# Helical attention in a fused two-layer kernel: rotations from one stacked operand, with a new order of work and one value tile per unit

## The diff under test

The host's arrays stay the same. The strips of `dots`, in which a head has 8 rows of 32, are now repeated in rows 8 to 23. From one `dots` result ScalarE, GpSimd and VectorE build one operand, `stack`: rows 0 to 7 and 16 to 23 hold the high part and rows 8 to 15 the low part, with constant rows for the bias. The rotation's weights hold the high part in the first two and the low part in the third, so that one matmul for each parity makes what four did. The weights are gathered by small transfers early in the kernel (GpSimd clears the place first). `project` and the staging of the bias go. The second half's values are made one tile per unit, and the order of the loop over u changes on TensorE, ScalarE, GpSimd and VectorE.

```diff
-        dot_q, dot_k = (lambda u: aslot(8 + u % 2)), (lambda u, k: aslot(10 + 2 * k + u % 2))
+        dot_q, dot_k = (lambda u: aslot(8 + u % 3)), (lambda u, k: aslot(11 + 3 * k + u % 3))
+        stack = lambda u, w: rslot(22 + 2 * w + u % 2)
+        by_parity = lambda v: v.rearrange("p (m c) -> p c m", c=2)
+        two_rows = lambda v: v.rearrange("p (c m) -> p c m", c=2)
...
+            sp.wait_ge(h_zero, 1)
+            for s in range(4):
+                for rep in range(3):
+                    r = T * s + HD * rep
+                    sp.dma_start(hc[r:r + HD, 0:8], ...).then_inc(qk_loaded, 16)
+            for s in range(4):
+                j, k = s // 2, s % 2
+                for g in range(4):
+                    for rep in range(3):
+                        sp.dma_start(blocks(mat[r:r + HD, a:a + w])[:, 2 * pr:2 * pr + 2, to], raw[...]).then_inc(strips_loaded, 16)
+                    sp.dma_start(blocks(mat[T * s + 24:T * s + 26, a:a + w])[...], bias[...]).then_inc(strips_loaded, 16)
             for k, (w, cols, n) in enumerate(((d["w0"], W0C, NE0), (d["w1"], W1C, NE1 // 2))):
...
@@ TensorE @@
             def rotate(u, w, j):
-                h, g = HEL[u]
-                n, pr = 4 * u + 2 * w + j, 2 * g + j
+                n = 4 * u + 2 * w + j
+                if j == 0:
+                    pe.wait_ge((h_qs, h_dk)[w], u + 1)
...
                 for c in range(2):
-                    bias, one = hel_bias(2 * pr + c)
-                    o = bank[2 + n % 4][:, c * 256:(c + 1) * 256]
-                    pe.matmul(o, bias, one, start=True, stop=False)
-                    last = mm3(o, whel(wh, 2 * pr + c), whel(wl, 2 * pr + c), qe_h(h, w)[:, cols], qe_l(h, w)[:, cols],
-                               False, True)
+                    for par in range(2):
+                        last = pe.matmul(bank[2 + n % 4][:, c * 256:(c + 1) * 256], whel(4 * (u % 4) + 2 * j + c, par),
+                                         stack(u, w)[:, par * 256:(par + 1) * 256], start=par == 0, stop=par == 1)
                 last.then_inc(h_hel, 1)
...
+            for t in range(HT):
+                values(t, blk(bank[6], t))
+            pe.wait_ge(h_w, 1)
+            for w in range(2):
+                dots(0, w)
             for u in range(len(HEL) + 2):
+                if u + 1 < len(HEL):
+                    dots(u + 1, 0)
                 if u < len(HEL):
                     for w in range(2):
-                        dots(u, w)
-                    for w in range(2):
...
                         for j in range(2):
                             rotate(u, w, j)
+                if 1 <= u <= len(HEL):
+                    score(u - 1, 0)
+                if u + 1 < len(HEL):
+                    dots(u + 1, 1)
+                if u == 7:
+                    project_out(0)
+                if u >= 2:
                     turn_weights(u - 2)
                 if 1 <= u <= len(HEL):
+                    score(u - 1, 1)
...
                 if 2 <= u <= 5:
                     pe.wait_ge(h_ets, u - 1)
+                    values(HT + u - 2, blk(bank[0], u - 2))
+                if u >= 2:
+                    weigh_values(u - 2)
@@ ScalarE: project goes, new are @@
+            def query(u):
+                g = u % 4
+                act.wait_ge(h_d, 2 * u + 1)
+                if u >= 3:
+                    act.wait_ge(h_s, 2 * u - 4)
+                act.activation(dot_q(u), bank[0], ACT.Identity, bias=q_bias(g))
+                act.activation(two_rows(stack(u, 0)), by_parity(bank[0]), ACT.Identity, bias=q_bias_lo(g), scale=m_second)\
+                    .then_inc(h_dq, 1)
+
+            def key(u):
+                g = u % 4
+                act.wait_ge(h_d, 2 * u + 2)
+                act.activation(dot_k(u, 0), bank[1], ACT.Identity, bias=k_bias_even(g), scale=m_even)
+                act.activation(two_rows(stack(u, 1)), by_parity(bank[1]), ACT.Identity, bias=k_bias_lo(g), scale=m_second)\
+                    .then_inc(h_hk, 1)
...
             for u in range(len(HEL) + 2):   # order: query(u + 1), squares(2u), squares(2u + 1), Exp of u - 2,
                                             # extract(u - 1, 0), key(u + 1), copy of turned weights u - 2,
                                             # inverse(2u), inverse(2u + 1), extract(u - 1, 1)
@@ GpSimd @@
+            def stack_q(u):
+                pool.wait_ge(h_dq, u + 1)
+                s = two_rows(stack(u, 0))
+                pool.tensor_tensor(s, by_parity(dot_q(u)), s.bitcast(F32), ALU.subtract).then_inc(h_qs, 1)
+            stack_q(0)
+            for u in range(len(HEL)):
+                add_squares(2 * u)
+                if u + 1 < len(HEL):
+                    stack_q(u + 1)
+                add_squares(2 * u + 1)
@@ VectorE: stage_bias, split_qk and mask_dot go, new is @@
+            def keys(u):
+                dve.wait_ge(h_hk, u + 1)
+                if u >= 3:
+                    dve.wait_ge(h_s, 2 * u - 4)
+                dve.tensor_scalar(dot_k(u, 1), bank[1], k_bias(u % 4), m_odd, ALU.add, ALU.mult)
+                s = two_rows(stack(u, 1))
+                dve.scalar_tensor_tensor(s, by_parity(bank[1]), k_bias(u % 4), s.bitcast(F32), ALU.add, ALU.subtract)\
+                    .then_inc(h_dk, 1)
...
             for u in range(len(HEL) + 2):   # order: extract(u - 1, 0), softmax_sum(u - 2), keys(u + 1),
                                             # extract(u - 1, 1), value tile, normalise(2u), normalise(2u + 1),
                                             # softmax_shift(u - 1), result(u - 2)
```

More of the change, by code:

```diff
@@ L676, in _ @@
                 last.then_inc(f_out, 1)
[L679 to L686, removed]
             def dots(u, w):
@@ L691, in dots @@
                 cols = slice(h * HN, (h + 1) * HN)
-                if u >= 1:
-                    pe.wait_ge((h_dq, h_dk)[w], u)
+                if g == 0 and w == 0:
+                    pe.wait_ge(y_lo, 2 + h)
                 if w == 0:
[L695 to L702, removed]
-                else:
[L704 to L707, removed]
+                    if u >= 1:
+                        pe.wait_ge(h_dq, u)
+                    if u >= 4:
+                        pe.wait_ge(h_ets, u - 3)
+                        pe.wait_ge(h_vb, HT + u - 3)
+                else:
+                    if u >= 1:
+                        pe.wait_ge(h_dk, u)
+                    if u == 3:
+                        pe.wait_ge(feat_ready, 16)
+                    if u >= 4:
+                        pe.wait_ge(h_o, u - 3)
                 mm3(bank[w], blk(xch[w], g), blk(xcl[w], g), yTh[:, cols], yTl[:, cols], True, True).then_inc(h_d, 1)
             def rotate(u, w, j):
-                h, g = HEL[u]
-                n, pr = 4 * u + 2 * w + j, 2 * g + j
+                n = 4 * u + 2 * w + j
+                if j == 0:
+                    pe.wait_ge((h_qs, h_dk)[w], u + 1)
                 if n == 3:
@@ L739, in score @@
                     for k in range(2):
[L740 to L744, removed]
+                        for j in range(2):
+                            o = pair[2][:, j, (2 * i + k) * P:(2 * i + k + 1) * P]
+                            rows = slice(64 * j, 64 * j + 64)
+                            pe.matmul(o, rot(4 * u + k)[rows, cols], rot(4 * u + 2 + k)[rows, cols],
+                                      start=True, stop=False, skip_group_check=True)
+                        for j in range(2):
+                            o = pair[2][:, j, (2 * i + k) * P:(2 * i + k + 1) * P]
+                            rows = slice(64 * j, 64 * j + 64)
+                            last = pe.matmul(o, dot_q(u)[rows, cols], dot_k(u, k)[rows, cols],
+                                             start=False, stop=True, skip_group_check=True)
                 last.then_inc(h_s, 1)
@@ L796, in _ @@
             n = turn4(lambda i: Y[:, i, :])
+            pe.wait_ge(f_sum, 2)
+            idle(3, 5)
             pe.wait_ge(feat_ready, n)
+            for t in range(HT):
+                values(t, blk(bank[6], t))
+            pe.wait_ge(h_w, 1)
             for w in range(2):
-                project(0, w, bank[6 + w])
-            pe.wait_ge(h_w, 1)
-            pe.wait_ge(h_bias, 1)
+                dots(0, w)
+            idle(7, 5)
             for u in range(len(HEL) + 2):
-                if u % 4 == 0 and u < len(HEL):
-                    pe.wait_ge(y_lo, 2 + u // 4)
-                    pe.wait_ge(h_ec, 2 + u // 2)
+                if u + 1 < len(HEL):
+                    dots(u + 1, 0)
@@ L825, in _ @@
+                if u == 1:
+                    pe.wait_ge(h_dk, 3)
+                    turn4(lambda i: Y[:, HT + i, :])
                 if 2 <= u <= 5:
-                    pe.wait_ge(h_dq, u + 1)
                     pe.wait_ge(h_ets, u - 1)
[L828 to L834, removed]
+                    values(HT + u - 2, blk(bank[0], u - 2))
@@ L1046, in extract @@
```

(96 more changed lines are left out.)

135 lines of the change are left out of this document (41 added, 94 removed).

## What the kernel has to compute

```python
q = x @ Wq.T + bq                      # k and v in the same way
qh = q.reshape(b, s, h, hd)            # hd = 8
q_hel = einsum('bshd,hed->bshe', qh, Whel) + bhel      # 64 values for each head; k_hel in the same way
qn = _scramble(_l2norm(q_hel.reshape(b, s, h, 32, 2)).transpose(0, 2, 3, 1, 4))
helical = einsum('bhpsc,bhptc->bhst', qn, kn) / 32
dot = einsum('bshd,bthd->bhst', qh, kh) / sqrt(hd)
attn = softmax(0.5 * dot + 0.5 * helical, axis=-1)
out = einsum('bhst,bthd->bshd', attn, vh).reshape(b, s, e) @ Wo.T + bo
```

## The kernel as it stood

| | |
|---|---|
| median of 3 runs | 547.87 us (543.26 to 549.84) |
| the profiled execution | 547.03 us, its span 545.2 us |
| TensorE busy | 476.4 us (87%) |
| VectorE busy | 415.3 us (76%) |
| ScalarE busy | 299.2 us (55%) |
| GpSimd busy | 99.6 us (18%) |
| mean granted TensorE clock | 0.959 |

### Profiler output for the unedited kernel

How to read it: one execution, slowest core, us unless ns; L and a number is a source line. 1 busy time by engine, 2 the same in 40 slices (tenths; PEclk the granted TensorE clock), 3 DMA queues, 4 the chain that set the end, 5 groups by cost and what they waited for, 6 DMA issues and landing times.

```text
span 545.2 us, 9242 instructions
## 1 busy us (share of the span) xinstructions
PE 476.4 (87%) x3091; PEld 345.7 (63%) x3113; DVE 415.3 (76%) x1020; ACT 299.2 (55%) x565; POOL 99.6 (18%) x104
## 2 busy tenths in 40 slices
PE   5774888999999998886886989999878889999996
PEld 2332446777777776443444978888765457777774
DVE  3479878677777775788888877788777758888886
ACT  4263136676677665332243667765642147777774
POOL 1020002221222110160000312331100022222220
PEclk9997899999999999897999989999997969999999
DMA  8961001011110100000010000000001010111101
GB/s 309 409 253 58 0 2 56 3 58 60 58 58 0 58 17 1 1 1 1 1 40 0 2 2 2 1 2 1 1 2 40 0 40 22 55 38 38 39 2 38
DMA packets 7570, 24.13 MB, mean 44 GB/s; under 512 B 790, under 2 KB 3014, under 8 KB 7404
## 3 DMA queue, kind: packets, MB, share of 16 engines
q1 hardware_dynamic: 7532, 23.63, 11.9%
HBM read 23.11 MB, written 0.52 MB: 43 GB/s over the span
## 4 chain that ended last, share of the span: by engine, by line
PE 57%; DVE 21%; issue 8%; ACT 7%; DMA 3%; SPq 2%; POOL 1%; DVEq 0%; ACTq 0%; POOLq 0%
PE pair L338 14%; PE pair L339 13%; PE pair L340 13%; DMA arena<-in_zT 3%; PE pair L743 2%; PE turn L338 1%; DVE Y L1296 1%; DVE st L1273 1%; DVE work L1472 1%; DVE arena L1650 1%; PE turn L332 1%; PE turn L514 1%; PE pair L721 1%; PE turn L339 1%; PE turn L340 1%
## 5 line engine op out<-in xcount | busy, mean ns | idle before, releaser
L338 PE MATMUL pair<-yTh,wh 128*128 128x512 f32 x134 | 62.7, 468 | 3.4 <-ACT work L957 3.3
L1758 DVE TENSOR_TENSOR pair<-work,turn 128x512 f32<-128x512 f32 x64 | 44.5, 696 | 17.9 <-ACT work L1122 16.3
L1122 ACT ACTIVATE work<-pair,vec 128x512 f32<-128x512 f32 x64 | 44.0, 688 | 24.4 <-PE pair L340 18.6
L339 PE MATMUL pair<-yTl,wh 128*128 128x512 f32 x134 | 53.3, 398 | 0.0
L340 PE MATMUL pair<-yTh,wl 128*128 128x512 f32 x134 | 53.1, 396 | 0.0
L1506 DVE TENSOR_TENSOR pair<-work,pair 128x512 f32<-128x512 f32 x48 | 33.3, 694 | 23.9 <-PE pair L340 20.6
L1177 POOL TENSOR_TENSOR wl<-wraw,wh 128x512 fp32r<-128x512 f32 x24 | 31.0, 1294 | 111.8 <-ACT wh L893 102.0
L957 ACT ACTIVATE work<-pair 128x512 f32<-128x512 f32 x64 | 38.3, 598 | 14.6 <-PE pair L340 13.7
L413 PE MATMUL pair<-g3b,zerob 128*128 128x512 bf16 x161 | 43.2, 411 | 0.9 <-issue 0.8
L981 ACT ACTIVATE ph<-pair 128x512 fp32r<-128x512 f32 x48 | 28.8, 599 | 24.2 <-DVE pair L1506 24.2
L338 PE MATMUL pair<-ph,wh 128*128 128x512 f32 x96 | 38.7, 403 | 2.6 <-DVE pl L1526 2.6
(11 more groups left out here) (297 smaller groups left out, 1168.9 us busy)
## 6 DMA issues: line engine op xcount, KB each, us to landing
wraw<-in_w SPq DMA_DIRECT2D x8, 768.0 KB, 4.3
arena<-in_zT SPq DMA_DIRECT2D x8, 514.0 KB, 10.6
arena<-in_z SPq DMA_DIRECT2D x8, 512.0 KB, 11.2
wraw<-in_w SPq DMA_DIRECT2D x7, 512.0 KB, 3.2
mat<-in_mat SPq DMA_DIRECT2D x1, 2312.0 KB, 18.7
row<-in_row SPq DMA_DIRECT2D x1, 576.0 KB, 18.6
X<-in_x SPq DMA_DIRECT2D x1, 512.0 KB, 4.2
arena<-in_w SPq DMA_DIRECT2D x1, 512.0 KB, 4.1
```

What stands on the lines that cost most here:

```text
L338: pe.matmul(out, ah, bh, start=start, stop=False)
L339: pe.matmul(out, ah, bl, start=False, stop=False)
L1122: act.activation(act_out[q % 2], UP1[q % 4], ACT.Relu, bias=vec[:, bass.ds(at, 1)])\
L1758: dve.tensor_tensor(UP1[q % 4], act_out[q % 2], bank[h], ALU.mult).then_inc(m["mul"], 1)
```

## Measured

The changed kernel takes 539.28 us (median of 10 runs, 532.17 to 541.72) against 548.86 us (median of 10 runs, 543.26 to 550.46) before: the medians differ by 9.6 us, 1.7%. A gain is clear; whether it is above 2%, to which the forecast gave 0.78, is not decided. The forecast was 532 us with 523 to 541 as its range, so the time lies inside, near the upper end.

The account below looks back on a forecast made before the run. The helical stage was taken to set the end, with TensorE in front and ScalarE and VectorE taking over after the change. Gains of 11 + 3.3 + 2 = 16 us led from 548 to 532 us, range 523 to 541.

Parts of the forecast that it names:

- TensorE stands in front: Helical stage: TensorE, busy 12.7 to 13.6 us of 13.3 to 14.1, is in front; relieved to about 9 to 10 us.
- The forecast of 1.4 us a unit: Helical stage: a unit of 13.1 us falls to 11.7 us, over eight units 8 x 1.4 = 11 us.
- ScalarE and VectorE take over the unit's length: Helical units: ScalarE rises from 8.6 to about 10.7 us, VectorE stays near 10.5; their hand-over loses some gain; unit 11.7 us.
- The bias staging: Before the helical stage: staging on VectorE from 277.63 to 280.98 us, ahead of the decoder's sum, goes, saving 3.3 us.
- The projection ahead of the dot products: Before the first dot products: the projection and its eviction no longer stand in front, about 2 us more gained.
- The early part is covered: Early part of the kernel: new masks, memsets and small transfers lie there and should be covered; no cost in the sum.
- The 76 small transfers: Ahead of the second expert's weights: in the no-gain case they delay the first expert stage by some 5 us.
- Strongest danger: ScalarE-VectorE hand-over or lower TensorE clock keeps units at 13 us while small transfers delay the first expert stage: about 549 us.

## Afterwards

### Why the forecast was right, and where its steps were wrong

**The main cause.** The gain comes from the helical stage, which is 10.85 us shorter from its first dot products to the addition of the value bias at its end (117.0 to 106.2 us), because a unit in the middle fell from 13.0 to 10.98 us. That took both halves of the change, the shorter rotation and the new order of work. The units measured:

| | 32 rotation matmuls a unit | 16 |
|---|---|---|
| old order of work | 13.0 us | 13.0 us |
| old order, Exp behind the squares | not tried | 11.6 to 12.1 us |
| new order and operand, one unit ahead | 12.4 us | 10.98 us |
| new operand, without working ahead | not tried | 20.2 us |

In the old order the unit was held by a ring past TensorE's rotations: softmax shift on VectorE, Exp on ScalarE, then the squares behind that Exp, GpSimd's sum, the inverse, the normalisation, the result, and the next scores out. Halving the matmuls there left the unit at 13.0 us; when the Exp was moved behind the squares as well, it fell to 11.6 to 12.1 us. The new order has the Exp behind the squares and makes the dot products, the query, the key and the stacked operand one unit ahead. With it the length of the rotations counts: made twice, they took 1.43 us longer on TensorE, the unit grew by 1.42 us to 12.4, and the kernel stood at 0.9965 of the time before. What the other parts of the change (the third set of operand buffers, one value tile in each unit) add was not taken apart.

The whole kernel's time is less sharp than the units. Halving the matmuls in the old order, which moved no middle unit, still gave 1.3% (0.7 to 1.9%) against 2.25% (1.75 to 2.75%) for the whole change; 3.0 us of it lie at the ends of the stage, and the rest was not found.

**"TensorE stands in front" was the wrong reading.** The forecast took TensorE as the limit since it was busy for 12.7 to 13.6 us of units of 13.3 to 14.1 us. The kernel before with half of the rotation matmuls, busy for 10.95 of 13.00 us, shows that in the middle units it was not: an engine that is handed its work in a ring can look full and still give nothing when it gets faster. The Trainium skill says on its page "Perfetto Trace Analysis", section "Identifying the Most-Contended Engine", that TensorE's matmul busy share is no good measure of how close it is to its roofline, and names the busy share of weight loads as one of two better ones. The trace agrees on the first point; but the weight loads were busy for 11.42 of 13.30 us, the highest share behind the matmuls, so the second would have pointed to TensorE as well. The forecast also set TensorE at 9 to 10 us a unit, with a parity projection in each of four units; the projections stood in two units and ahead of the stage, and TensorE is busy for 10.54 us.

The forecast of 1.4 us a unit, 11 us in all, met 10.85 us in part by luck. The middle units gave 2.0 us, not 1.4, the first ones less, and about 2.8 us are the 128 value matmuls, which moved from the first unit to the time ahead of the stage.

**"ScalarE and VectorE take over the unit's length" was right in part.** The forecast put ScalarE's work at 10.7 us and the unit at 11.7 us. ScalarE and VectorE are each busy for 9.9 us of 10.98. ScalarE's number was 0.8 us too high since it started from 8.6 us, a mean over windows of which one (14.1 us) was longer than a unit; a unit alone had 8.2 us, and the three added evictions, of 0.77 us each, brought 1.7 us net. TensorE did not leave the ring: longer rotations made the unit longer by as much. With half of the rotation matmuls left out the unit is still 10.80 us, since the 8 matmuls took 2.20 us where 16 had taken 2.46: TensorE then waits for VectorE's normalisation to free the rotation banks.

**The bias staging: 3.3 us forecast, 0.8 us gained.** The six operations stood on VectorE without idle time ahead of the decoder's sum, and the forecast counted their length. With them gone VectorE waits 2.61 us in the same place for TensorE's feed-forward product. A row without idle time shows that its engine was not waiting, not that what comes next could have started sooner; the producer's end had to be read (before, TensorE's product ended at 280.1 us and the sum began at 280.98).

**The projection ahead of the dot products: 2 us forecast; they came, and were spent again.** The last input of the dot products, the low part of the tokens, was ready 16.4 us behind the decoder's sum before (18.0 us in one of three traces) and 14.4 us after, in all five traces of the changed code. But the new order puts the values of four tiles in front of the first dot products, 128 small matmuls, and these began 2.7 us after their input was ready (297.4 and 300.10 us). A part of that is the clock: in this execution the 128 matmuls took 4.0 us and were granted 0.56 of the clock. In two other traces of the same code (the rotations made twice; the weight preparation left out) they were granted 1.00 and took 2.8 us, and from the sum to the dot products it was 15.9 us, 0.8 us less than before and not 0.4 us more. The forecast did not speak of these four value tiles. That the dot products could start sooner ahead of them was read from the trace and not tried.

**"The early part is covered": about 2.8 us lost.** The norm ahead of the feed-forward ends 2.8 us later. GpSimd's new preparation of the weights (it masks them first) holds up tiny VectorE operations in a layer norm and in the softmax ahead of it: 1.61, 1.24, 1.02 and 1.01 us in the norm, where 0.16 us is their length. Across this place it was 7.64 us before, 10.42 us after, and 6.16 us with the preparation left out, which took the kernel to 532.7 us. The Trainium skill states on its page "SBUF — State Buffer", section "SBUF: two separate sides", that VectorE and GpSimd share a pair of ports under an exclusive lock which is held for a whole instruction; it names the VectorE operations that need the pair, those with two inputs in SBUF or in a two-port mode. By that rule such an operation would be let in when the GpSimd instruction it met is over, and the trace agrees: the four end at 241.4, 242.7, 243.7 and 244.8 us, and so do four GpSimd instructions. The 76 small transfers, which the forecast named as the strongest danger, did not show much: they had the second expert's weights fetched at 47.94 us instead of 42.1 us, and ScalarE took those up only at 85.9 us; the expert stage ran 1.2 us later, and from 57 to 76 us TensorE was granted 0.90 of its clock, 0.97 before.

**The sum.** Forecast 11 + 3.3 + 2 = 16 us. Measured in the profiled executions 10.85 + 0.8 - 0.4 - 2.8 + 0.2 = 8.6 us. The large term met its number, by luck in part; the small ones were each an engine's busy time or an order of work that was priced without asking what it met.

**Strongest danger.** The forecast's way to no gain (the unit kept at 13 us by the hand-over) did not come about, but the changed kernel with the dot products, query, key and stacked operand made in the same unit instead of one ahead shows how near it is: with the same operand and the same matmuls, 20 us a unit and 586.8 us.

### What to carry to other kernels

Before you take work off an engine that looks full, follow one period of the loop from any instruction back to itself in the timeline; in the steady part of the loop only what lies on that ring pays, and what holds it can be one instruction in the wrong place of another engine's order, as the Exp was here. When an operand gets a longer way of production to make its use cheaper, make it one period ahead in the same change, or the longer way is what you measure. Price a removed operation by what its successor would then wait for, and look for GpSimd's long instructions beside VectorE's short ones.

### What the runs showed of the hardware that was not expected

- VectorE operations on 128x4 elements took 1.0 to 1.6 us instead of 0.16 us while GpSimd worked on tiles of 512 to 1440 columns, and ended with GpSimd's instructions; with GpSimd idle the same took 0.16 to 0.17 us. The statistics ahead of them (0.87 us for four) were not held up beside the same GpSimd work.
- The time of this kernel goes with the granted clock from run to run. Over the runs of the changed kernel the mean clock went from 0.939 (541.15 us) to 0.967 (532.17 us), over those of the kernel before from 0.946 (552.57 us) to 0.972 (543.84 us). The changed kernel's mean over all runs was 0.952 and that of the kernel before 0.961. At equal clock the change stands further ahead: 535.46 us at 0.960 against 547.59 to 549.11 us at 0.959. The same 128 value matmuls took 4.0 us at 0.56 of the clock and 2.8 us at 1.00. Part of the lower mean lies from 240 to 262 us, where the longer preparation leaves TensorE waiting (first the kernel before, then the changed kernel):

```profile
240.00:262.00 22.00, 15.68 (x171) 8.26 (x172) 18.93 (x71) 5.47 (x18) 1.00 (x1) 0.84 0.00 1
```

```profile
240.00:262.00 22.00, 15.12 (x128) 7.18 (x128) 19.86 (x61) 4.70 (x16) 4.75 (x4) 0.77 0.00 1
```

  With the changed kernel's preparation left out, the stretch was granted 0.84. Whether the change causes the whole difference in the mean is open. In the changed kernel without work ahead, TensorE was idle for a third of each unit and its clock was 0.75 in the stage, 0.914 in the mean.
